# Cross attention of a two-layer decoder on one Trainium2 core: the softmax's bounds and maximum shared out anew between VectorE and GpSimd

## The chip, the cores and the metric

One core of a Trainium2 chip runs the whole program. The metric is the device time of one execution in microseconds; the kernel before takes 1417.9 us, the median of three runs.

## What is computed

A decoder of two layers with layer norm behind each residual. The change touches the cross attention of the second layer (called E in the kernel): 8 sequences (batches) of 256 queries and 256 keys, 16 heads of 16.

```python
attn = jnp.einsum('bhqd,bhkd->bhqk', q, k) * scale
attn = jnp.clip(attn, -CLAMP, CLAMP)
attn = jax.nn.softmax(attn, axis=-1)
attn = jnp.where(jnp.any(jnp.isnan(attn)), jnp.asarray(1.0 / Nkv, attn.dtype), attn)
x = jnp.einsum('bhqk,bhkd->bqhd', attn, v).reshape(B, Nq, Cq)
return x @ Wo + bo
```

The layers are `x = layernorm(x + f(x))`, with f in turn an attention, a similarity with the context and a gated feed-forward net (layer 0), then a linear attention (D), the cross attention above (E) and a mixture of experts (F).

## The kernel before

The program runs in stages: layer 0's attention and similarity (0 to some 250 us), its feed-forward net (to some 640 us), then D and E of layer 1 interleaved (to some 1065 us), the experts (to some 1400 us) and the end. In the stage of D and E, E of one batch runs beside D of later batches; the last two batches' E has no D beside it.

**The order of the work is written out by hand.** `de_items()` (L125) gives each piece of a batch the rounds in which its steps run, and `de_steps(engine)` (L143) sorts them by round and by a priority; the tables `PLACE` (L111) and `LATER` (L118) shift single steps, some of them on one engine only. Every engine goes through its list in order and waits for semaphores on the way, so an instruction that waits holds up all that stands behind it on its engine.

The work of E on one pair of heads is a `PAIR`, 8 for each batch and 64 in all. Each has three steps, spread over rounds:

- step 0: PE multiplies queries by keys (L1240, four matmuls that fill a wide bank of 128x1024 scores, banks 8 and 9 in turn). VectorE takes the maximum of each row (L1857), bounds it above and below (L1859), and in one pass bounds the scores below and subtracts the maximum (L1864). The result goes to `shiftE`, a ring of three.
- step 1: PE transposes `shiftE` (L466, eight matmuls) once VectorE has drained the bank; ScalarE takes the exponential (L1546) into a ring of three that the trace names `staging`; GpSimd bounds these probabilities between 0 and 1 (L718, one pass over 128x1024).
- step 2, for every second pair: PE multiplies probabilities by values (L1261) once GpSimd has counted both pairs.

```python
1252  n, us = b * PAIRS + p, use["E", "s", b, p]
1253  pe.wait_ge(us.drained, us.done)
```

When a batch's eight pairs are through, PE projects the output (L458 to L460 on `eo`). Step 1 of `EFIN` on VectorE adds the residual (L1816), takes the statistics (L478, L483) and a variance (L486); GpSimd raises it to the power of minus one half (`ln_pow`, L492, `lnE_rstd`), and VectorE scales (L497). Later steps of `EFIN` route the tokens to experts (`route`, `slot`), and `SLOTS` scatters each batch's rows to the slots of their experts by eight indirect DMAs from GpSimd's queue (L738, L740).

Three lines of the tables matter here. For all engines `("PAIR", 0)` is put a round later. For GpSimd alone, `("EFIN", 1): -0.5` and `("EFIN", 6): -2` put the layer norm's power and a part of the routing ahead of a pair's step 0 (priority 0) in the same round; on PE and VectorE step 1 of `EFIN` keeps priority 5 and stands at the end of the round. Before the change GpSimd has no work in a pair's step 0.

Of the kernel before, what the change touches and what calls it, by code (L numbers as in the profile page):

```python
# [226 lines left out]
def build(nc, a, out):  # L227
    ctx, mid, early, late = ExitStack(), ExitStack(), ExitStack(), ExitStack()
    first_pieces, dw_scope, part, fpart, cpart = (ExitStack() for _ in range(5))
    with ctx:  # L230
# [9 lines left out]
        def ring(n, make):  # L240
            return [make(i) for i in range(n)]
# [145 lines left out]
        qk_raw, qk_hi = sbp("qk_raw", [P, KC, S]), ring(2, lambda i: sbp(f"qk_hi{i}", [P, KC, S], F32R))  # L387
        qk_lo = [sbp("qk_lo0", [P, KC, S], F32R), ctx_room[1].bitcast(F32R)]
        q_e, k_e = ([x[:, i, :].rearrange("p (j s) -> p j s", j=PAIRS) for i in range(2)] for x in (xt_hi, xt_lo))
        top_e = ring(2, lambda i: sbp(f"topE{i}", [P, 2 * TT]))  # L390
        shift_e = ring(3, lambda i: sbp(f"shiftE{i}", [P, 2 * TT, S]))
        prob_e = [stage_room[:, i * 4 * S:(i + 1) * 4 * S].rearrange("p (i k s) -> p i k s", i=2, k=TT) for i in range(3)]
        xtf = sbp("xtf", [P, KC, S])
# [8 lines left out]
        l_db, l_eb = sem("l_db"), sem("l_eb")  # L402
        s_dwo, s_ew = sem("dwo"), sem("ew")
        s_xb, s_cthi = {k: sem(f"xb_{k}") for k in "DE"}, {k: sem(f"ct_hi_{k}") for k in "DE"}
        s_vone, s_prob = sem("ones"), sem("e_prob")
        s_qkhi, s_qklo, w_qk, l_qk = sem("e_qkhi"), sem("e_qklo"), ring(2, lambda i: sem(f"w_qk{i}")), ring(2, lambda i: sem(f"l_qk{i}"))
        s_rm, s_re, s_rf, s_rb, s_rs, s_sh = (sem(f"r_{n}") for n in ("m", "e", "f", "b", "s", "sh"))
        s_seen, s_slot = sem("r_seen"), sem("r_slot")
# [187 lines left out]
        def pool_program(pool):  # L596
# [92 lines left out]
            for name, step, args in DE["pool"]:  # L689
# [12 lines left out]
                elif name == "EPRE" and step == 0:  # L702
                    context(B + args[0])
                elif name == "EPRE" and step < 3:
                    b, = args
                    n, u = 2 * b + step - 1, use["E", "kq"[step - 1], b]
                    pool.wait_ge(u.drained, u.done)
                    stored(pool, b, step - 1)
                    if n == 1:
                        pool.wait_ge(s_ctx, B)  # L710
                    pool.e.tensor_tensor(qk_lo[step - 1][:, :, :], qk_raw[:, :, :], f(qk_hi[step - 1][:, :, :]),
                                         ALU.subtract).then_inc(s_qklo, 1)
                elif name == "PAIR" and step == 1:
                    b, p = args
                    n, u = b * PAIRS + p, use["E", "p", b, p, 1]
                    pool.wait_ge(u.drained, u.done)
                    pr = prob_e[n % 3].rearrange("p i k s -> p (i k s)")
                    pool.e.tensor_scalar(pr, pr, 1.0, 0.0, ALU.min, ALU.max).then_inc(s_prob, 1)  # L718
                elif name == "EFIN":
                    b, = args  # L720
                    if step == 1:
                        ln_pow(pool, "E", b)
                    elif step == 6 and b < B - 1:
                        one_hot(pool, b)
                        set_shares(pool, b)
                    elif step == 7:
                        if b < B - 1:
                            add_seen(pool, b)
                elif name == "SLOTS":
                    b, = args  # L730
                    pool.wait_ge(w_empty, 16 * (1 + NE))
                    pool.wait_ge(s_slot, b + 1)
                    pool.wait_ge(s_x["E"], b + 1)
                    t = step % TT
                    for j in range(TOPK):
                        at = bass.IndirectOffsetOnAxis(ap=slot[b % 2][:, t, j:j + 1], axis=0)
                        if step < TT:
                            pool.e.indirect_dma_start(x_slots, at, x_tok[:, b * TT + t, :], None).then_inc(w_slots[b % 2], 16)  # L738
                        else:
                            pool.e.indirect_dma_start(slot_codes, at, codes[:, b * TT + t, j:j + 1], None).then_inc(w_codes[b % 2], 16)  # L740
# [212 lines left out]
        def tensor_program(pe):  # L953
# [184 lines left out]
            for name, step, args in DE["pe"]:  # L1138
# [103 lines left out]
                    made.then_inc(u.filled, 1)  # L1242
                elif name == "PAIR" and step == 1:
                    b, p = args
                    n, us = b * PAIRS + p, use["E", "s", b, p]
                    pe.wait_ge(us.drained, us.done)
                    for i in range(2):
                        u = use["E", "p", b, p, i]
                        pe.wait_ge(u.drained, u.turn)
# [3 lines left out]
                elif name == "PAIR" and args[1] % 2:  # L1253
                    b, p = args
                    n, u = b * PAIRS + p, use["E", "a", b, p // 2]
                    pe.wait_ge(use["E", "v", b].drained, use["E", "v", b].done)
                    pe.wait_ge(s_prob, n + 1)
                    pe.wait_ge(u.drained, u.turn)
                    for kt in range(TT):
                        for j in range(4):  # L1260
# [355 lines left out]
        def vector_program(dve):  # L1616
# [206 lines left out]
            for name, step, args in DE["dve"]:  # L1823
# [27 lines left out]
                    values("E", b, v_e[b % 2], ebv, use["E", "a", b - 2, QUADS - 1] if b >= 2 else None)  # L1851
                elif name == "PAIR" and step == 0:
                    b, p = args
                    n, u, top = b * PAIRS + p, use["E", "s", b, p], top_e[p % 2]
                    scores = u.ap[:, :].rearrange("p (m s) -> p m s", s=S)
                    dve.wait_ge(u.filled, u.full)
                    dve.mark(dve.e.tensor_reduce(top[:, :], scores, AX.X, ALU.max))  # L1857
                    dve.wait_own()
                    dve.mark(dve.e.tensor_scalar(top[:, :], top[:, :], lim, -lim, ALU.min, ALU.max))  # L1859
                    dve.wait_own()  # L1860
                    if n >= 3:
                        old = use["E", "p", *divmod(n - 3, PAIRS), 1]
                        dve.wait_ge(old.filled, old.full)
                    dve.e.scalar_tensor_tensor(out=shift_e[n % 3][:, :, :], in0=scores, scalar=-lim,  # L1864
                                               in1=top[:, :, None].to_broadcast([P, 2 * TT, S]), op0=ALU.max,
                                               op1=ALU.subtract).then_inc(u.drained, 1)
                elif name == "EFIN":
                    b, = args
                    finish("E", step, b)
# [262 lines left out]
```

## Time and profile before

| what | value |
|---|---|
| median of three runs | 1417.9 us (1417.04 to 1418.7) |
| span of the profiled execution | 1413.4 us |
| PE busy | 1280.7 us, 91% |
| VectorE busy | 918.6 us, 65% |
| GpSimd busy | 795.5 us, 56% |
| ScalarE busy | 578.2 us, 41% |
| instructions | 23131 |

The profiled execution is known by its span, from its first instruction to its last; the runs' times also hold what lies around it, some 4.5 us. The shares are averages over stages with different limits, so the stage of the change, 700 to 1065 us, is read by itself. In the slices of the page (40 of them, 35.3 us each) PE stands at 9 tenths through the first 27, that is to some 954 us, then at 8, 7 and 6, and VectorE at 8 or 9 from 706 to 1024 us.

### The profile page before, as it was taken

Reading aid. Unit: us, or ns where it says so; the run is one execution under the profiler, and the core shown is the slowest. Engines: PE = TensorE matmul, PEld = TensorE weight load, DVE = VectorE, ACT = ScalarE, POOL = GpSimd, SP = SyncE. Lnnn points to the kernel's source line nnn. Section 1 sums busy time; section 2 is a strip of 40 time slices with the busy share of each in tenths; the row PEclk is TensorE's granted clock in tenths of the full one; section 3 lists DMA queues with packets and bytes.
Section 4 is the critical chain, followed back from the end, with each engine's and each line's share of the span. In section 5 each row is a group of like instructions: output and inputs, shape, how many; then the busy total and the mean of one; then the engine's idle time right before and its main releaser. Section 6 shows DMA issues by size and latency. Waiting matters only on the chain.

```text
span 1413.4 us, 23131 instructions
## 1 busy us (share of the span) xinstructions
PE 1280.7 (91%) x9073; PEld 1091.5 (77%) x9073; DVE 918.6 (65%) x1729; ACT 578.2 (41%) x1172; POOL 795.5 (56%) x761
## 2 busy tenths in 40 slices
PE   6998899999999999999999999998762899999970
PEld 5997688888888888886777767776542899999970
DVE  4756622552272254225688988998864899999966
ACT  3566411121121112113455545544431677777732
POOL 3444566576576666644333454655665348888832
PEclk9998999999999999999999999999985899999995
DMA  6101233233443323321444235444713656666605
GB/s 185 40 12 46 60 103 91 97 120 89 127 127 91 102 75 112 97 66 40 125 126 120 75 89 125 92 107 135 243 34 53 250 205 224 224 232 235 232 21 167
DMA packets 63101, 169.53 MB, mean 120 GB/s; under 512 B 11029, under 2 KB 30735, under 8 KB 55056
## 3 DMA queue, kind: packets, MB, share of 16 engines
q1 hardware_dynamic: 52432, 122.19, 29.3%
q0 software_dynamic: 10560, 45.86, 9.1%
q8 instruction: 72, 1.18, 0.4%
q14 instruction: 37, 0.30, 0.1%
HBM read 138.57 MB, written 33.38 MB: 122 GB/s over the span
## 4 chain that ended last, share of the span: by engine, by line
PE 72%; DVE 15%; issue 4%; POOL 3%; ACT 2%; DMA 2%; SPq 1%; another core or an unknown queue 0%; ACTq 0%; POOLq 0%
PE bank L458 15%; PE bank L460 15%; PE bank L459 15%; PE bank L1345 9%; PE bank L466 5%; PE bank L1104 3%; PE bank L1185 3%; DVE topE L1857 2%; PE bank L1172 2%; DVE shiftE L1864 1%; PE bank L1198 1%; PE bank L1261 1%; DVE topE L1859 1%; DVE aw L1839 1%; DVE x_tok L2025 1%
## 5 line engine op out<-in xcount | busy, mean ns | idle before, releaser
L1728 DVE CAST hid_hi<-bank 128x512 fp32r<-128x512 f32 x96 | 66.4, 691 | 254.9 <-ACT bank L1460 253.8
L600 POOL TENSOR_TENSOR wpiece_lo<-wraw,wpiece_hi 128x1024 fp32r<-128x1024 f32 x88 | 212.3, 2413 | 7.3
L460 PE MATMUL bank<-hid_hi,wpiece_hi 128*128 128x512 f32 x512 | 200.8, 392 | 0.0
L459 PE MATMUL bank<-hid_lo,wpiece_hi 128*128 128x512 f32 x512 | 200.4, 391 | 0.0
L458 PE MATMUL bank<-hid_hi,wpiece_lo 128*128 128x512 f32 x512 | 200.2, 391 | 0.0
L598 POOL TENSOR_SCALAR wpiece_hi<-wraw 128x1024 fp32r<-128x1024 f32 x88 | 94.2, 1071 | 154.6 <-PE bank L460 128.2
L1460 ACT ACTIVATE bank<-bank,ffn_scales 128x512 f32<-128x512 f32 x64 | 42.4, 662 | 304.4 <-PE bank L460 304.4
L458 PEld LDWEIGHTS bank<-hid_hi,wpiece_lo 128*128 128x128 f32 x512 | 96.1, 188 | 21.8 <-DVE hid_lo L1730 0.8
L459 PEld LDWEIGHTS bank<-hid_lo,wpiece_hi 128*128 128x128 f32 x512 | 96.2, 188 | 21.3
L460 PEld LDWEIGHTS bank<-hid_hi,wpiece_hi 128*128 128x128 f32 x512 | 96.2, 188 | 20.6
L458 PE MATMUL bank<-xgT_hi,w_lo 128*128 128x256 f32 x368 | 106.5, 289 | 1.4 <-DVE xgT_lo L1935 1.4
L1609 ACT ACTIVATE bank<-bank,w1raw 128x256 f32<-128x256 f32 x184 | 74.9, 445 | 72.9 <-PE bank L460 72.9
L459 PE MATMUL bank<-xgT_lo,w_hi 128*128 128x256 f32 x368 | 104.3, 283 | 0.0
L460 PE MATMUL bank<-xgT_hi,w_hi 128*128 128x256 f32 x368 | 104.2, 283 | 0.0
L1345 PE MATMUL bank<-w_hi,gh_lo 128*128 128x256 f32 x368 | 102.9, 280 | 0.0
L1345 PE MATMUL bank<-w_hi,gh_hi 128*128 128x256 f32 x368 | 102.4, 278 | 0.0
L1345 PE MATMUL bank<-w_lo,gh_hi 128*128 128x256 f32 x368 | 102.4, 278 | 0.0
L765 POOL TENSOR_TENSOR w_lo<-w2raw,w_hi 128x256 fp32r<-128x256 f32 x92 | 77.3, 856 | 39.3 <-ACT w_hi L1584 38.6
L718 POOL TENSOR_SCALAR staging<-staging 128x1024 f32<-128x1024 f32 x64 | 66.5, 1043 | 58.3 <-ACT staging L1546 58.1
L1546 ACT ACTIVATE staging<-bank 128x512 f32<-128x512 f32 x128 | 69.5, 594 | 43.3 <-PE bank L466 42.7
L466 PE MATMUL bank<-ident,shiftE 128*128 128x128 f32 x512 | 72.3, 284 | 14.5 <-DVE shiftE L1864 12.8
L1857 DVE TENSOR_REDUCE topE<-bank 128x4 f32<-128x1024 f32 x64 | 77.8, 1215 | 6.5 <-PE bank L1240 6.2
(342 smaller groups left out, 3651.7 us busy)
## 6 DMA issues: line engine op xcount, KB each, us to landing
wraw<-in_C_w SPq DMA_DIRECT2D x88, 512.0 KB, 3.6
w2raw<-in_F_w SPq DMA_DIRECT2D x8, 1152.0 KB, 6.7
w1raw<-in_F_w SPq DMA_DIRECT2D x8, 1028.0 KB, 7.3
split_qk<-qk_hi SPq DMA_DIRECT2D x64, 128.0 KB, 3.3
xt_lo<-split_qk SPq DMA_DIRECT2D x8, 1024.0 KB, 5.1
xt_hi<-split_qk SPq DMA_DIRECT2D x8, 1024.0 KB, 5.1
split_qk<-qk_lo SPq DMA_DIRECT2D x32, 128.0 KB
split_qk<-ctx_raw SPq DMA_DIRECT2D x32, 128.0 KB, 2.9
```

What stands on the lines that cost most here:

```text
L458: pe.e.matmul(o, sl, mh, start=start and i == 0, stop=False)
L459: pe.e.matmul(o, sh, ml, start=False, stop=False)
L460: made = pe.e.matmul(o, sh, mh, start=False, stop=stop and i == n - 1)
L466: made = pe.e.transpose(dst, src, ident[0:n, 0:n])
L598: pool.mark(pool.e.tensor_scalar(pair[0], raw, 1.0, 0.0, ALU.mult, ALU.add))
L600: pool.e.tensor_tensor(pair[1], raw, f(pair[0]), ALU.subtract).then_inc(done, 1)
L718: pool.e.tensor_scalar(pr, pr, 1.0, 0.0, ALU.min, ALU.max).then_inc(s_prob, 1)
L765: pool.e.tensor_tensor(w2[n % 6][1][:, 1, :], w2_cols(*divmod(n, NQ))[:, 1, :], f(w2[n % 6][0][:, 1, :]), ALU.subtract).then_inc(s_w2lp, 1)
L1345: made = pe.e.matmul(u.ap[:, t * D:(t + 1) * D], hh[:, i, st], ww[:, i, :], start=fc == 0 and k == 0 and t == 0, stop=fc == FC - 1 and k == 2,
L1546: act.e.activation(prob_e[n % 3][:, i, :, :], u.ap[:, :].rearrange("p (k s) -> p k s", k=TT), ACT.Exp, scale=scale_e).then_inc(u.drained, 1)
L1609: made = act.e.activation(u.ap[:, cols], u.ap[:, cols], ACT.Gelu, bias=w1raw[j % 4][:, c:c + 1])
L1857: dve.mark(dve.e.tensor_reduce(top[:, :], scores, AX.X, ALU.max))
```

## The change

VectorE's three instructions for a pair become four of 128x256, one for each row block. Each bounds the scores from above (the smaller of score and bound), writes them to `shiftE`, and keeps the row's maximum in a column of `topE` as its accumulator output. GpSimd then bounds from below and subtracts the maximum, in place in `shiftE`, with four instructions of 128x256, and signals PE. GpSimd's pass over the probabilities is gone; PE's product with the values waits for ScalarE's exponentials of both pairs. `topE` becomes a ring of three.

```diff
-        top_e = ring(2, lambda i: sbp(f"topE{i}", [P, 2 * TT]))
+        top_e = ring(3, lambda i: sbp(f"topE{i}", [P, 2 * TT]))
@@ GpSimd
-                elif name == "PAIR" and step == 1:
+                elif name == "PAIR" and step == 0:
                     b, p = args
-                    n, u = b * PAIRS + p, use["E", "p", b, p, 1]
+                    n, u = b * PAIRS + p, use["E", "s", b, p]
                     pool.wait_ge(u.drained, u.done)
-                    pr = prob_e[n % 3].rearrange("p i k s -> p (i k s)")
-                    pool.e.tensor_scalar(pr, pr, 1.0, 0.0, ALU.min, ALU.max).then_inc(s_prob, 1)
+                    for m in range(2 * TT):
+                        sh = shift_e[n % 3][:, m, :]
+                        made = pool.e.tensor_scalar(sh, sh, -lim, top_e[n % 3][:, m:m + 1], ALU.max, ALU.subtract)
+                    made.then_inc(s_shift, 1)
@@ PE
-                    n, us = b * PAIRS + p, use["E", "s", b, p]
-                    pe.wait_ge(us.drained, us.done)
+                    n = b * PAIRS + p
+                    pe.wait_ge(s_shift, n + 1)
...
-                    pe.wait_ge(s_prob, n + 1)
+                    for pair in (p - 1, p):
+                        shown = use["E", "p", b, pair, 1]
+                        pe.wait_ge(shown.drained, shown.done)
@@ VectorE
-                    n, u, top = b * PAIRS + p, use["E", "s", b, p], top_e[p % 2]
+                    n, u = b * PAIRS + p, use["E", "s", b, p]
+                    top = top_e[n % 3]
                     scores = u.ap[:, :].rearrange("p (m s) -> p m s", s=S)
                     dve.wait_ge(u.filled, u.full)
-                    dve.mark(dve.e.tensor_reduce(top[:, :], scores, AX.X, ALU.max))
-                    dve.wait_own()
-                    dve.mark(dve.e.tensor_scalar(top[:, :], top[:, :], lim, -lim, ALU.min, ALU.max))
-                    dve.wait_own()
...
-                    dve.e.scalar_tensor_tensor(out=shift_e[n % 3][:, :, :], in0=scores, scalar=-lim,
-                                               in1=top[:, :, None].to_broadcast([P, 2 * TT, S]), op0=ALU.max,
-                                               op1=ALU.subtract).then_inc(u.drained, 1)
+                    for m in range(2 * TT):
+                        made = dve.e.tensor_scalar(shift_e[n % 3][:, m, :], scores[:, m, :], lim, -lim, ALU.min, ALU.max,
+                                                   accum_out=top[:, m:m + 1])
+                    made.then_inc(u.drained, 1)
```

GpSimd's work on a pair moves from the pair's step 1 to its step 0, which the tables place elsewhere in the round. The first place is batch 2's layer norm of E on GpSimd. Before (L718 is the pass over the probabilities of a pair, L492 the layer norm's power, L738 a scatter DMA):

```order
L718 TENSOR_SCALAR staging<-staging 128x1024 [waits drained6]
L492 TENSOR_TENSOR lnE_rstd<-lnE_rstd,minus_half 128x2 [waits lnE_var]
L718 TENSOR_SCALAR staging<-staging 128x1024 [waits drained6] x2
L575 TENSOR_TENSOR seen<-seen,both 128x8 [waits r_b,r_seen,filled4]
L577 TENSOR_TENSOR seen<-seen,both 128x8 [waits own_pool]
L738 DMA x_slots<-x_tok,slot 16384x256 [waits lnE_x,r_slot]
```

and after, the same place (L719 is the subtraction, four for a pair):

```order
L719 TENSOR_SCALAR shiftE<-shiftE,topE 128x256 [waits drained9]
L719 TENSOR_SCALAR shiftE<-shiftE,topE 128x256 x3
L492 TENSOR_TENSOR lnE_rstd<-lnE_rstd,minus_half 128x2 [waits lnE_var]
L719 TENSOR_SCALAR shiftE<-shiftE,topE 128x256 [waits drained9]
L719 TENSOR_SCALAR shiftE<-shiftE,topE 128x256 x3
L719 TENSOR_SCALAR shiftE<-shiftE,topE 128x256 [waits drained8]
L719 TENSOR_SCALAR shiftE<-shiftE,topE 128x256 x3
L575 TENSOR_TENSOR seen<-seen,both 128x8 [waits r_b,r_seen,filled4]
L577 TENSOR_TENSOR seen<-seen,both 128x8 [waits own_pool]
L740 DMA x_slots<-x_tok,slot 16384x256 [waits lnE_x,r_slot]
```

Two pairs' subtractions now stand behind the layer norm's power, which waits for VectorE's variance. On VectorE the first of these two pairs stands ahead of that variance:

```order
L1866 TENSOR_SCALAR shiftE,topE<-bank 128x256 [waits filled5,filled9]
L1866 TENSOR_SCALAR shiftE,topE<-bank 128x256 x3
L1820 TENSOR_TENSOR resid<-bank,x_tok 128x512 [waits xb_E,filled7]
L478 BN_STATS lnE_stats<-resid 128x6 [waits drained7]
L478 BN_STATS lnE_stats<-resid 128x6
L483 BN_AGGR lnE_mv<-lnE_stats 128x2 [waits own_dve]
L483 BN_AGGR lnE_mv<-lnE_stats 128x2
L486 TENSOR_SCALAR lnE_rstd<-lnE_mv 128x2 [waits own_dve]
L1866 TENSOR_SCALAR shiftE,topE<-bank 128x256 [waits filled6,filled9]
L1866 TENSOR_SCALAR shiftE,topE<-bank 128x256 x3
```

VectorE thus finishes with that pair's scores before it turns to the residual, as it did before. The third place is further on in GpSimd's list after the change, at the scatters and the next batch's first pair:

```order
L598 TENSOR_SCALAR ctx_hi<-ctx_raw 96x512 [waits filled5,l_ctx1]
L600 TENSOR_TENSOR ctx_lo<-ctx_raw,ctx_hi 96x512 [waits own_pool]
L740 DMA x_slots<-x_tok,slot 16384x256 x2
L742 DMA slot_codes<-codes,slot 16640x1 x2
L719 TENSOR_SCALAR shiftE<-shiftE,topE 128x256 [waits drained8]
L719 TENSOR_SCALAR shiftE<-shiftE,topE 128x256 x3
```

Before, a pass over probabilities stood behind these four DMAs; now a subtraction does, for which PE's transposes wait. ScalarE's and SP's lists are as they were.

## Rows read from the trace of the kernel before

**Rows 1.** Windows: length, busy PE, PEld, DVE, ACT, POOL, PEclk, DMA.

```profile
750.00:800.00 50.00, 49.84 (x476) 38.15 (x472) 44.48 (x69) 27.17 (x55) 19.90 (x21) 1.00 0.37 104
...
1000.00:1050.00 50.00, 38.18 (x354) 29.23 (x346) 42.99 (x84) 23.30 (x53) 30.51 (x39) 0.96 0.51 185
```

**Rows 2.** What PE waited for, 700 to 950 us (total us, times, longest).

```profile
PE bank L1240 <- DVE shiftE L1864: 2.6, 4, 1.8
```

**Rows 3.** What PE waited for, 950 to 1065 us.

```profile
PE bank L466 <- DVE shiftE L1864: 12.8, 10, 2.3
PE bank L1261 <- POOL staging L718: 4.8, 3, 3.4
```

**Rows 4.** VectorE's groups, 700 to 1065 us (busy us, mean ns | idle before).

```profile
L1864 DVE SCALAR_TENSOR_TENSOR shiftE<-bank,topE 128x1024 f32<-128x1024 f32 x64 | 78.4, 1225 | 2.2
L1857 DVE TENSOR_REDUCE topE<-bank 128x4 f32<-128x1024 f32 x64 | 77.8, 1215 | 6.5 <-PE bank L1240 6.2
...
L1859 DVE TENSOR_SCALAR topE<-topE 128x4 f32<-128x4 f32 x64 | 30.3, 474 | 2.2
...
L1777 DVE TENSOR_TENSOR v_e<-bank,ebv 128x256 f32<-128x256 f32 x16 | 6.0, 413 | 0.0
```

**Rows 5.** GpSimd's groups over the whole span.

```profile
L718 POOL TENSOR_SCALAR staging<-staging 128x1024 f32<-128x1024 f32 x64 | 66.5, 1043 | 58.3 <-ACT staging L1546 58.1
...
L645 POOL TENSOR_SCALAR uT<-vpad,wconv 128x256 f32<-128x256 f32 x16 | 7.5, 482 | 20.8 <-ACT vpad L1371 20.8
```

**Rows 6.** GpSimd's groups, 700 to 1065 us.

```profile
L680 POOL TENSOR_TENSOR x_tok<-x_tok,ebo 128x256 f32<-128x256 f32 x14 | 10.0, 733 | 9.2 <-PE bank L466 6.0 <-remote 3.2
...
L492 POOL TENSOR_TENSOR lnE_rstd<-lnE_rstd,minus_half 128x2 f32<-128x2 f32 x8 | 5.8, 724 | 54.8 <-DVE lnE_rstd L486 54.8
```

**Rows 7.** Timeline, batch 2, end of one batch's output projection.

```profile
870.91 0.48 PE L1240 MATMUL bank<-xt_lo,xt_hi 64*128 64x256 f32 x4
...
875.06 0.28 PE L460 MATMUL bank<-eo_hi,ctxT_E_hi 128*128 128x256 f32 x1
...
876.70 1.09 PE L466 MATMUL bank<-ident,shiftE 128*128 128x128 f32 x8
...
877.17 0.17 DVE L486 TENSOR_SCALAR lnE_rstd<-lnE_mv 128x2 f32<-128x2 f32 x1
...
877.42 0.73 POOL L492 TENSOR_TENSOR lnE_rstd<-lnE_rstd,minus_half 128x2 f32<-128x2 f32 x1 [7.53 <-DVE lnE_rstd L486]
...
878.14 2.04 POOL L718 TENSOR_SCALAR staging<-staging 128x1024 f32<-128x1024 f32 x2
```

**Rows 8.** Timeline of GpSimd, the stretch behind it.

```profile
882.26 1.10 POOL L738 DMA_INDIRECT x_slots<-x_tok,slot  x1 [1.61 <-DVE slot L1921]
...
889.79 1.02 POOL L738 DMA_INDIRECT x_slots<-x_tok,slot  x1 [0.15 <-issue]
...
893.65 0.96 POOL L740 DMA_INDIRECT slot_codes<-codes,slot  x1 [0.30 <-issue]
```

**Rows 9.** Timeline of PE at the same place.

```profile
895.62 1.09 PE L466 MATMUL bank<-ident,shiftE 128*128 128x128 f32 x8
```

**Rows 10.** Window from batch 5's layer norm on GpSimd to batch 6's.

```profile
1009.51:1038.96 29.45, 22.34 (x216) 17.04 (x215) 28.28 (x57) 12.75 (x30) 19.12 (x26) 1.00 0.58 215
```

**Rows 11.** Timeline of PE, 1012 to 1053 us.

```profile
1012.61 1.09 PE L466 MATMUL bank<-ident,shiftE 128*128 128x128 f32 x8 [2.33 <-DVE shiftE L1864]
...
1033.88 1.09 PE L466 MATMUL bank<-ident,shiftE 128*128 128x128 f32 x8 [0.63 <-DVE shiftE L1864]
...
1045.92 1.09 PE L466 MATMUL bank<-ident,shiftE 128*128 128x128 f32 x8
...
1052.49 1.94 PE L1261 MATMUL bank<-staging,v_e 128*32 128x256 f32 x16 [3.45 <-POOL staging L718]
```

**Rows 12.** Windows at one wait of PE and behind it.

```profile
837.00:840.00 3.00, 1.41 (x11) 1.05 (x12) 2.97 (x5) 0.00 (x0) 2.46 (x4) 1.00 0.00 0
840.00:844.00 4.00, 4.00 (x33) 2.58 (x30) 3.61 (x6) 1.36 (x3) 3.36 (x4) 0.57 0.19 66
```

More of the change, by code:

```diff
@@ L404, in build @@
         s_xb, s_cthi = {k: sem(f"xb_{k}") for k in "DE"}, {k: sem(f"ct_hi_{k}") for k in "DE"}
-        s_vone, s_prob = sem("ones"), sem("e_prob")
+        s_vone, s_shift = sem("ones"), sem("e_shift")
         s_qkhi, s_qklo, w_qk, l_qk = sem("e_qkhi"), sem("e_qklo"), ring(2, lambda i: sem(f"w_qk{i}")), ring(2, lambda i: sem(f"l_qk{i}"))
```

## The prediction

> **What bounds the kernel now.** I read the windows of the stage first, then PE's waits in its two parts, and last the timelines at the places where GpSimd's list changes. From 750 to 800 us PE is busy 49.84 of 50 us, VectorE 44.48 and GpSimd 19.90 [rows 1]: PE bounds this part, and in 700 to 950 us it waits for VectorE's shifted scores 2.6 us in all [rows 2]. From 1000 to 1050 us PE falls to 38.18 us, VectorE holds 42.99 and GpSimd 30.51 [rows 1]. There, from 950 to 1065 us, PE waits 12.8 us for shifted scores, ten times, and 4.8 us for GpSimd's pass over the probabilities [rows 3]. So less VectorE work can return at most some 20 us, nearly all of it behind 950 us. GpSimd has room on average; but it works a list in order, and PE now waits for what stands in that list.
>
> **VectorE.** Before, a pair costs 1.215 + 0.474 + 1.225 = 2.9 us [rows 4]. The four new instructions are not in the trace. The nearest row is a 128x256 pass that reads a bank, 413 ns [rows 4]; four of them take 1.65 us, and that is my value. If pipelining shortens them as it does the two of GpSimd's row below, it is less, some 1.3 us; if each needs as much again for its accumulator, 3.3 us. At 1.65 VectorE gains 1.3 us a pair, 80 us of 64 pairs, nearly all of it cover that PE does not need before 950 us.
>
> The bounding of the maxima, L1859, shows a mean of 474 ns for four columns [rows 4], more than the 413 ns of 256 columns, so something seems to hold it up; held like that, a new instruction would take up to twice its 413 ns, which is the upper end above. The Trainium skill, "SBUF — State Buffer", section "Who interferes with whom", has `tensor_scalar` contend with GpSimd for a shared port pair, but not in the form that also writes out its accumulator; by that the new instructions would be free of such holds, which speaks against the fourth rival below. No row here shows the new form.
>
> **GpSimd.** The pass that goes takes 1.043 us [rows 5]. A 128x256 `tensor_scalar` with a column as its scalar takes 482 ns [rows 5]; with a little overlap four take 1.84 us, my value. The bounds are a quarter of the large pass, 0.26 us each or 1.04 a pair, and a 128x256 `tensor_tensor`, 733 ns [rows 6], 2.9 us a pair. In sum GpSimd gains 0.8 us a pair, 51 us in a stage of 365 us, where it is far from full. Added up like that it would be free, and what PE gets back from VectorE would make the kernel faster. The Trainium skill speaks there too: "GPSIMD Engine Reference", section 4.1 "Engine selection", wants elementwise work on VectorE but calls one-input work on GpSimd roughly line rate. The rows agree, 482 against 413 ns; by that alone the move costs next to nothing and the sum would be the faster rival below. My sum differs because of where the work stands.
>
> **The layer norm in front of a pair.** In batch 2, PE's projection ends at 875.34 (875.06 + 0.28), and PE transposes the next pair at 876.70 without a wait [rows 7]. GpSimd runs `lnE_rstd` from 877.42 to 878.15, because VectorE's variance ends at 877.34 [rows 7]. The times of both hang on the end of the projection, so neither gets away from the other. After the change that pair's subtraction stands behind `lnE_rstd`: 878.15 + 1.84 + 0.1 for the semaphore = 880.1, and PE, which works in order and is the bound, waits from 876.70: 3.4 us. GpSimd already sat idle 54.8 us in front of these eight instructions [rows 6]; what it idles over now is PE's work. Batches 0 to 4 have the same place (the last with little D beside it): 5 x 3.4 = **+17.0 us**.
>
> **The scatters in front of a pair.** Behind it GpSimd does a second pair, two counts, and two DMAs that need `slot`, which comes from PE's later matmuls and so also shifts by 3.4: first DMA at 882.26 + 3.4 = 885.7 [rows 8]. Then DMAs at 1.26 us, a subtraction (1.84), two biases and the split of the context (3.4), four more DMAs (5.2; from 889.79 to 894.61 and the gaps around it before [rows 8]) and the subtraction for the next batch's first pair: 885.7 + 2.4 + 1.84 + 3.4 + 5.2 + 1.84 = 900.4. PE wants that pair at 895.62 [rows 9] + 3.4 = 899.0. With the semaphore that is 1.5 us, for batches 1 to 4, which have DMAs of the batch before: **+6.0 us**.
>
> **E without D.** From batch 5's layer norm to batch 6's, 29.45 us, GpSimd is busy 19.12 us [rows 10]. Eight pairs now cost 14.7 in place of 8.3: 25.5, and with 0.3 us between each of eight DMAs 27.9. From the last transposes, at 1033.88 [rows 11], to the layer norm, the end of this window, it is 5.1 us, and no subtraction can use them, as the next stands behind that norm: 27.9 + 0.1 + 5.1 = 33.1, +3.7. PE's own work between some of the pairs adds a little; I take **+4 us**. GpSimd becomes the bound here.
>
> **The tail.** After batch 6's layer norm (from 1038.96) come three subtractions, two counts and two DMAs, 0.73 + 3 x 1.84 + 0.47 + 2.56 + 0.1 = 9.4, so the last transposes start at 1048.4 and not at 1045.92, +2.4; but the last product's 3.45 us wait for the pass over probabilities goes [rows 11]: **-1 us**.
>
> **What goes.** The 2.6 us of [rows 2], and the slow clock behind such a wait: with PE busy 1.41 of 3 us, the granted clock of the next 4 us was 0.57 [rows 12], so part of them at 1.2 GHz in place of 2.4; they cost 4 x 0.43 = 1.7. Of the waits between 950 and 1009 us, 2 us; the others turn into waits for GpSimd. **-6.3 us.**
>
> **What the clock takes.** The new waits are longer than the one of [rows 12]. I price four of them at 1.7 us and take three in four, as the wait of 2.33 us at 1012.61 was followed by transposes at their usual 1.09 us [rows 11]: **+5.1 us.**
>
> Sum: 17.0 + 6.0 + 4 - 1 - 6.3 + 5.1 = +24.8. The profiled span is 1413.4, and the median of the runs lies 4.5 us above it; the difference goes onto the median: **1442.7, I say 1443 us.**
>
> **Rivals.**
>
> *The relief of VectorE decides (faster).* If a GpSimd instruction takes a quarter of the large pass, 0.26 us, a pair costs GpSimd no more than now. The layer norm's wait falls to 2.6 us, 13 in five batches; the scatters cost nothing, the cycle of E alone is PE's (22.34 busy of 29.45 [rows 10]), and PE's waits of 2.6 + 12.8 + 4.8 go with 1.7 of clock: 13 - 21.9 = -9, some 1409 us. It decides below some 0.33 us an instruction. For it: those waits exist; against it: the 482 ns row has the same shape and the same kind of scalar. 0.13.
>
> *It cancels.* Waits that go and waits that come are of one size, 20 and 23 us without the clock; if the new ones lie in part where PE would have waited anyway, nothing is left: 1418. 0.06.
>
> *GpSimd falls behind (slower still).* At 733 ns an instruction a pair takes 2.9 us: 1.06 more: the five norms take 5.3 more, the scatters, with two pairs in a row, 2.1 x 4, and the cycle of E alone 8.5: 1443 + 22 = 1465. The in-place operand and a second operation speak for some of it. 0.11.
>
> *The new VectorE form is no cheaper.* At 3.3 us a pair VectorE stays the bound behind 950 us, and none of the waits goes; with the norms' waits that is 1443 + 6, some 1449. 0.08, within my range.
>
> **How the numbers follow.** My forecast has the remaining 0.62. The range reaches 5 us beyond the faster rival's value, its clock being unsure, and to the slower one's: **1404 to 1466**; half of the second and a part of the first may lie outside, and a tenth for what I have not seen. 0.2% of the time, 2.8 us, is about what a measurement of this kernel can tell. Faster 0.13, the same 0.06, slower 0.62 + 0.11 + 0.08 = 0.81.
>
> **What would show it.** In the profile after: L1866 at some 0.4 us and L719 at some 0.48; a wait of PE's transposes for L719 of 3 to 4 us right after each projection of batches 0 to 4, where `lnE_rstd` still has its idle time in front; a smaller one at the next batch's first pair; VectorE idle in 950 to 1050 us and GpSimd over 40 of 50 there; no wait of L1265 for GpSimd. I am wrong if PE's waits for L719 sum to less than 15 us, or if `lnE_rstd` ends before PE has finished the projection's next work.

## The result and the profile after

The changed kernel takes 1577.7 us (median of four runs), the kernel before 1417.5 beside it. The ratio is put at 1.1175, interval 1.1141 to 1.1209; the two medians alone give 1.113. It is slower, as forecast, but by 160 us, not by 25, and 112 us beyond the range. (The profiled execution is the slowest of the four, 1583.75 us with a span of 1582.0: a run's time holds 1.8 us beside its span, not 4.5, which was the distance between the span of one execution and the median of others.)

The page's busy times and two of its 40 slice lines, and behind them the clock line of the kernel before:

```profile
span 1582.0 us, 23661 instructions
...
PE 1344.3 (85%) x9073; PEld 1139.3 (72%) x9073; DVE 833.1 (53%) x2049; ACT 582.7 (37%) x1172; POOL 1018.8 (64%) x953
...
POOL 4353765765765765347767878688787435888841
PEclk9998999999999999998989787978765599999995
```

```profile
PEclk9998999999999999999999999999985899999995
```

VectorE is 85 us less busy, GpSimd 223 us more. PE has the same 9073 matmuls, and yet 1344.3 busy us in place of 1280.7: they ran more slowly, and the clock line shows why: 8 and less of 10 in most slices from the 19th to the 32nd, where before the fall begins with the 30th, at the end of E. So of 169 us of span 64 are slower matmuls and 105 are time in which PE stood.

The groups that answer to [rows 4] and [rows 5], with VectorE's second row for each accumulator:

```profile
L1866 DVE TENSOR_SCALAR_CACHE_REDUCE shiftE<-bank 128x256 f32<-128x256 f32 x256 | 93.0, 419 | 41.1 <-PE bank L1242 41.1
...
L1866 DVE DVE_READ_ACCUMULATOR shiftE<-bank 128x1 f32 x256 | 21.2, 83 | 0.0
...
L719 POOL TENSOR_SCALAR shiftE<-shiftE,topE 128x256 f32<-128x256 f32 x256 | 288.4, 1140 | 45.0 <-DVE shiftE L1866 43.8
```

VectorE's step is as cheap as priced: the four passes with their reads overlap to 1.45 us, from the first row to the end of the last (2.9 before):

```profile
929.71 0.41 DVE L1866 TENSOR_SCALAR_CACHE_REDUCE shiftE<-bank 128x256 f32<-128x256 f32 x1
...
931.08 0.08 DVE L1866 DVE_READ_ACCUMULATOR shiftE<-bank 128x1 f32 x1
```

GpSimd's instruction is not: 1140 ns, where I had 482 and an upper end of 733. A pair costs 4.5 us there, not 1.84. What PE waited for from 690 to 1230 us, in the place of [rows 2] and [rows 3] (the two largest rows):

```profile
PE bank L466 <- POOL shiftE L719: 130.3, 41, 6.1
PE bank L1242 <- DMA xt_hi<-split_qk: 1.7, 1, 1.7
```

No wait for VectorE's scores is left, none for GpSimd at the product with the values (L1265), and 130.3 us stand at the transposes. The place of [rows 7], batch 2's layer norm on GpSimd (the two lists of a timeline, all engines and GpSimd alone):

```profile
933.47 0.28 PE L460 MATMUL bank<-eo_hi,ctxT_E_hi 128*128 128x256 f32 x1
...
935.58 0.17 DVE L486 TENSOR_SCALAR lnE_rstd<-lnE_mv 128x2 f32<-128x2 f32 x1
...
941.13 1.97 PE L466 MATMUL bank<-ident,shiftE 128*128 128x128 f32 x8 [5.95 <-POOL shiftE L719]
```

```profile
935.83 0.72 POOL L492 TENSOR_TENSOR lnE_rstd<-lnE_rstd,minus_half 128x2 f32<-128x2 f32 x1 [5.91 <-DVE lnE_rstd L486]
936.57 8.98 POOL L719 TENSOR_SCALAR shiftE<-shiftE,topE 128x256 f32<-128x256 f32 x8
```

It is the wait that was forecast, in its place: GpSimd idles 5.91 us in front of the norm, and two pairs stand behind it. It is 5.95 us long and not 3.4, as the subtraction that PE wants takes 4.5. The transposes then take 1.97 us in place of 1.09. Windows from this norm to batch 3's, from batch 5's to batch 6's (the place of [rows 10]), and around the wait (as in [rows 12]); columns as in [rows 1]. Behind them stands batch 3's norm in the kernel before, where batch 2's is at 877.42:

```profile
935.83:1007.60 71.77, 55.48 (x449) 41.61 (x449) 32.52 (x123) 26.10 (x53) 55.02 (x60) 0.83 0.36 73
1139.15:1199.00 59.85, 35.79 (x213) 27.89 (x213) 18.55 (x97) 13.51 (x28) 47.06 (x51) 0.69 0.18 71
937.00:941.13 4.13, 0.00 (x1) 0.01 (x1) 0.14 (x2) 0.00 (x0) 4.13 (x5) 0.66 0.00 0
941.13:945.00 3.87, 3.87 (x20) 2.95 (x24) 0.28 (x1) 1.19 (x2) 3.87 (x4) 0.50 0.00 0
945.00:949.00 4.00, 4.00 (x44) 3.37 (x37) 2.34 (x9) 1.36 (x3) 2.23 (x5) 0.98 0.19 66
```

```profile
925.03 0.73 POOL L492 TENSOR_TENSOR lnE_rstd<-lnE_rstd,minus_half 128x2 f32<-128x2 f32 x1 [7.53 <-DVE lnE_rstd L486]
```

A batch takes 71.8 us (47.6 before), one of E alone 59.9 (29.45 before). PE was busy for 0.00 us of the last 4.13 us of the wait; the 3.87 us behind it run at a granted clock of 0.50, that is at 1.2 GHz, and the next 4 us are at 0.98. GpSimd is not full on average, 55 of 72 us: the time follows the chain of a pair, PE, VectorE, GpSimd, PE. In the chain of work that ended last, the page gives GpSimd 20% of the span in place of 3, and 13 of these 20 to L719.

### The profile page after: what moved, and what is told of

Its sections match the earlier page's. It is cut to its first block, busy times and chain, and to the rows that moved or that the text cites. A ratio compares the mean times of both kernels' runs of the same rounds, so it can differ in the third digit from the quotient of the medians.

```text
span 1582.0 us, 23661 instructions
## 1 busy us (share of the span) xinstructions
PE 1344.3 (85%) x9073; PEld 1139.3 (72%) x9073; DVE 833.1 (53%) x2049; ACT 582.7 (37%) x1172; POOL 1018.8 (64%) x953
## 4 chain that ended last, share of the span: by engine, by line
PE 61%; POOL 20%; DVE 8%; issue 6%; DMA 2%; ACT 2%; SPq 1%; POOLq 0%; ACTq 0%
PE bank L458 13%; PE bank L460 13%; POOL shiftE L719 13%; PE bank L459 13%; PE bank L1349 8%; PE bank L466 4%; PE bank L1106 3%; POOL x_slots L740 2%; PE bank L1187 2%; PE bank L1174 1%; POOL slot_codes L742 1%; PE bank L1200 1%; DVE x_tok L2027 1%; DVE shiftE L1866 1%; POOL x_tok L680 1%
## 5 line engine op out<-in xcount | busy, mean ns | idle before, releaser
L719 POOL TENSOR_SCALAR shiftE<-shiftE,topE 128x256 f32<-128x256 f32 x256 | 288.4, 1140 | 45.0 <-DVE shiftE L1866 43.8
L466 PE MATMUL bank<-ident,shiftE 128*128 128x128 f32 x512 | 95.1, 346 | 130.3 <-POOL shiftE L719 130.3
L466 PEld LDWEIGHTS bank<-ident,shiftE 128*128 128x128 f32 x512 | 75.5, 178 | 143.3 <-POOL shiftE L719 139.9
L1866 DVE TENSOR_SCALAR_CACHE_REDUCE shiftE<-bank 128x256 f32<-128x256 f32 x256 | 93.0, 419 | 41.1 <-PE bank L1242 41.1
L1843 DVE TENSOR_TENSOR aw<-bank,mask_d 128x768 f32<-128x768 f32 x64 | 61.2, 956 | 89.8 <-PE bank L1187 88.5
```

What stands on the lines that cost most here:

```text
L466: made = pe.e.transpose(dst, src, ident[0:n, 0:n])
L719: made = pool.e.tensor_scalar(sh, sh, -lim, top_e[n % 3][:, m:m + 1], ALU.max, ALU.subtract)
L1843: dve.e.tensor_tensor(aw[n % 4][:, :, :], u.ap[:, :].rearrange("p (g s) -> p g s", g=2)[:, :, 0:3 * P], mask_d[:, None, :].to_broadcast([P ...
L1866: made = dve.e.tensor_scalar(shift_e[n % 3][:, m, :], scores[:, m, :], lim, -lim, ALU.min, ALU.max, accum_out=top[:, m:m + 1])
```

## The experiments

My theory after the result: GpSimd's price is the greater part (from 1.84 to 4.5 us a pair), the place in its list the smaller. Rivals: the place and the new chain alone cost it, at any price; or the price is that of the place (in-place data, neighbours on VectorE and the DMAs).

### What sets the price

Eighteen forms on spare data, in front of the stage, in the kernel before:

```diff
+            pool.mark(pool.e.tensor_scalar(trial[:, 0:S], trial[:, S:2 * S], -lim, col, ALU.max, ALU.subtract))
+            pool.wait_own()
...
+            pool.mark(pool.e.tensor_scalar(trial[:, 0:S], trial[:, S:2 * S], lim, -lim, ALU.min, ALU.max))
+            pool.wait_own()
```

> The kernel before, with eighteen GpSimd tensor_scalar instructions of 128x256 on spare data, each waited for, put in front of the stage of D and E, and one 128x1024 tensor_tensor with a broadcast column; nothing is computed with their results. Theory 1 (the pair of operations sets the price): maximum with a number and then subtraction of a column takes 1.14 us here too, in place or not, while one operation alone, or two with numbers only, takes under 0.5 us. Theory 2 (in place): only the in-place form takes 1.14 us, the same form into another tile under 0.5. Theory 3 (the neighbours: VectorE and the DMAs hold GpSimd up in the changed kernel): all forms of two operations take under 0.5 us here, where VectorE is nearly idle. The broadcast subtraction of 128x1024 takes some 2.4 us, as the two-input passes of that size elsewhere in this kernel.

The timeline of GpSimd there (start, us). L689 is the change's form, L691 the same in place, L695 subtraction of a column alone, L699 maximum and subtraction with numbers, L705 times a number plus a column, L715 times a column times a number (the form of [rows 5]), L719 the two bounds, L721 maximum and addition of a column, L729 the broadcast:

```profile
642.95 1.15 POOL L689 TENSOR_SCALAR shiftE<-shiftE 128x256 f32<-128x256 f32 x1
644.21 1.14 POOL L691 TENSOR_SCALAR shiftE<-shiftE 128x256 f32<-128x256 f32 x1
...
646.70 0.93 POOL L695 TENSOR_SCALAR shiftE<-shiftE 128x256 f32<-128x256 f32 x1
...
648.98 1.07 POOL L699 TENSOR_SCALAR shiftE<-shiftE 128x256 f32<-128x256 f32 x1
...
652.43 0.48 POOL L705 TENSOR_SCALAR shiftE<-shiftE 128x256 f32<-128x256 f32 x1
...
656.59 0.48 POOL L715 TENSOR_SCALAR shiftE<-shiftE 128x256 f32<-128x256 f32 x1
...
658.17 0.40 POOL L719 TENSOR_SCALAR shiftE<-shiftE 128x256 f32<-128x256 f32 x1
658.68 1.14 POOL L721 TENSOR_SCALAR shiftE<-shiftE 128x256 f32<-128x256 f32 x1
...
662.21 1.89 POOL L729 TENSOR_TENSOR shiftE<-shiftE,topE 128x1024 f32<-128x1024 f32 x1
```

Place, neighbours and in-place data change nothing (1.15 and 1.14 here, 1.14 in the changed kernel). The pair of operations does. Of the forms tried only multiply and multiply, multiply and add, and minimum and maximum took 0.40 to 0.56 us; every other pair took 1.07 to 1.16. Why these pairs are fast is not shown. My first theory missed in two things. One operation alone is no cheaper class: it took 0.85 (L709, L711, with a number) to 0.93 us (with a column). Nor are two operations with numbers: (maximum, subtract) took 1.07 us, (minimum, maximum) 0.40. The broadcast took 1.89, less than the 2.4 expected.

### The price at half: one pass, and a fast pair

```diff
-                    for m in range(2 * TT):
-                        sh = shift_e[n % 3][:, m, :]
-                        made = pool.e.tensor_scalar(sh, sh, -lim, top_e[n % 3][:, m:m + 1], ALU.max, ALU.subtract)
-                    made.then_inc(s_shift, 1)
+                    sh = shift_e[n % 3][:, :, :]
+                    pool.e.tensor_tensor(sh, sh, top_e[n % 3][:, :, None].to_broadcast([P, 2 * TT, S]),
+                                         ALU.subtract).then_inc(s_shift, 1)
```

> The changed kernel, with GpSimd's four subtractions of a pair replaced by one 128x1024 tensor_tensor with the column broadcast; the bound from below is left out, which this input never reaches. Theory 1 (GpSimd's price of 4.5 us a pair makes the loss): the pass takes some 2.4 us, 2.1 less a pair, and the time falls from 1578 to 1450 to 1465, which is the place of the work at a price of 2.4. Rival (the chain from VectorE through GpSimd to PE and its place in the list make the loss, at any price): it stays above 1530. If the broadcast form is dearer than 4 us, it tells nothing of either.

Measured: 1466.8 us, ratio 1.037 (1.0344 to 1.0395), 2 us above the theory's range and far from the rival's; the pass took 1.89 us. Its pass is also one instruction in place of four, so this run alone does not tell the price of the operations from the count. Then four instructions again, in a fast pair:

```diff
-                        made = dve.e.tensor_scalar(shift_e[n % 3][:, m, :], scores[:, m, :], lim, -lim, ALU.min, ALU.max,
+                        made = dve.e.tensor_scalar(shift_e[n % 3][:, m, :], scores[:, m, :], -1.0, lim, ALU.mult, ALU.min,
@@
-                        made = pool.e.tensor_scalar(sh, sh, -lim, top_e[n % 3][:, m:m + 1], ALU.max, ALU.subtract)
+                        made = pool.e.tensor_scalar(sh, sh, -1.0, top_e[n % 3][:, m:m + 1], ALU.mult, ALU.add)
```

> The changed kernel in a form of the same number of instructions: VectorE multiplies by -1 and keeps the minimum, GpSimd multiplies by -1 and adds that minimum, one of the three pairs of operations that took some 0.5 us among the single prices; the bounds are left out. Theory (the pair of operations sets the price, the price the greater part of the loss): L719 falls from 1.14 to 0.48 us in its place in the kernel, and the time to that of the one-pass kernel, 1455 to 1480, as a pair costs 1.84 in place of 1.89 us. Rival (four instructions with a column each cost as much as they did, because of the place): L719 above 0.9 us, time above 1540.

Measured: 1461.7 us, ratio 1.0335 (1.0305 to 1.0365), with L719 at 477 ns (its group of 690 to 1130 us):

```profile
L719 POOL TENSOR_SCALAR shiftE<-shiftE,topE 128x256 f32<-128x256 f32 x256 | 118.2, 477 | 64.8 <-DVE shiftE L1866 64.2
```

The theory holds: same place, same count, VectorE's passes at 419 ns as in the changed kernel, and 116 of the 160 us are gone with the pairs of operations. But this is the price that my sum assumed, and against the runs of the kernel before on the same chip it gives +48, the one pass +52, where the sum gave +25. The one-pass kernel shows where the rest lies. Its busy times, PE's waits from 690 us on, and windows at the first norm:

```profile
span 1466.6 us, 23469 instructions
...
PE 1308.4 (89%) x9073; PEld 1112.0 (76%) x9073; DVE 840.4 (57%) x2049; ACT 580.3 (40%) x1172; POOL 850.1 (58%) x761
```

```profile
PE bank L466 <- POOL shiftE L718: 47.3, 22, 4.9
```

```profile
782.00 1.97 PE L466 MATMUL bank<-ident,shiftE 128*128 128x128 f32 x8 [3.28 <-POOL shiftE L718]
834.87 1.71 PE L466 MATMUL bank<-ident,shiftE 128*128 128x128 f32 x8 [3.30 <-POOL shiftE L718]
```

```profile
778.70:782.00 3.30, 0.02 (x2) 0.00 (x1) 1.92 (x12) 0.04 (x1) 2.63 (x3) 0.78 0.08 21
782.00:786.00 4.00, 4.00 (x24) 3.04 (x28) 0.40 (x1) 1.19 (x2) 1.80 (x1) 0.50 0.00 0
786.00:790.00 4.00, 4.00 (x40) 3.09 (x32) 1.68 (x5) 1.36 (x3) 0.00 (x0) 0.82 0.17 56
```

The norm's wait is 3.3 us (forecast 3.4). Span +53.2 splits into 27.7 of PE's busy time and 25.5 of standing. The forecast had 21.4 for the standing (all terms but the clock's) and only 3.4 for the clock. One such wait costs 4 x 0.50 + 4 x 0.18 = 2.7 us of slow clock here, not 1.7 three times in four, and there are more of them: 22 waits, where I priced the clock of four.

Two more places of this kernel: the next batch's first pair, at the scatters that follow batch 1's norm, and the window from batch 5's norm to batch 6's:

```profile
857.65 1.09 PE L466 MATMUL bank<-ident,shiftE 128*128 128x128 f32 x8 [2.24 <-POOL shiftE L718]
```

```profile
1051.97:1092.74 40.77, 28.27 (x213) 22.61 (x213) 19.58 (x97) 13.19 (x28) 25.85 (x26) 0.79 0.41 155
```

E of one batch alone takes 40.8 us in place of 29.45 [rows 10]. Of the 11.3 us more, 5.4 are time in which PE stands (12.5 in place of 7.1) and 5.9 are slower matmuls, at a clock of 0.79 in place of 1.00. GpSimd is busy for 25.85 of the 40.77 us, so it is not full there either.

### The place in the list

In both kernels the layer norm's power goes behind the pair:

```diff
-    "pool": {("EFIN", 1): -0.5, ("EFIN", 6): -2},
+    "pool": {("EFIN", 1): 0.25, ("EFIN", 6): -2},
```

> The one-pass kernel, with the layer norm's power of E put behind the pair's subtraction in the same round of GpSimd's list (0.25 in place of -0.5 in the table). Theory (a wait of 3.3 us stands at each of seven layer norms, and the slow clock behind it costs as much again): the waits of 3.3 us go, the granted clock comes back to 0.95 or more from 0.84 to 0.89, and the time falls from 1467 by 23 for the waits and 15 to 25 for the clock, to 1415 to 1432. Rival (GpSimd's list is too full, the waits move to the next pair): above 1450.

Measured: 1435.9 us, ratio 1.0157 (1.014 to 1.0174), 31 less than without. Between the two profiled executions the span falls by 37.9 us, of which 15.5 are PE's busy time (1292.9 in place of 1308.4): the slow clock goes with the waits. The expectation of 1415 to 1432 was missed by 4: the waits at the norms of the batches with D are gone, but those of E alone only moved, and 30.9 us of waits are left:

```profile
PE bank L466 <- POOL shiftE L718: 30.9, 19, 4.9
```

> The changed kernel as it is, at 1.14 us an instruction, with the layer norm's power of E behind the pair's subtraction, as in the one-pass kernel's variant. Theory (price and place both count): the waits of 5.9 us at seven layer norms shrink to some 2 to 3 us, as GpSimd begins 3 us earlier; with the clock 1525 to 1555. Rival (at this price GpSimd is behind at every pair and the place does not matter): 1568 or more.

Measured: 1538.9 us, ratio 1.0881 (1.0847 to 1.0914): 39 less than the changed kernel, inside what the theory said. Price and place both count. Whether the place costs more at the high price (39 against 31 us) is not shown: measured from the kernel before beside each run, it is 35 against 30.

The scatters' place, in the kernel with the fast pair and the later norm:

```diff
 LATER = {
+    "pool": {("SLOTS", 2): 1},
```

> The kernel with the fast pair of operations (1.84 us a pair on GpSimd), with the layer norm's power behind the pair's subtraction, and with two of the four scatters that stood in a row put a round later on GpSimd's list, so that a subtraction stands between them. The bounds are left out, as in the fast form. Theory (place sets the rest of the loss: the scatters' place costs some 2 us of waiting and 2 us of slow clock in batches 1 to 4, and the stretch of E without D is GpSimd's): the two places with 1.5 to 2.3 us of waiting go or shrink below 1, the time falls below the 1436 of the one-pass kernel with the later norm by 8 to 15, to 1418 to 1428. Rival (GpSimd's sum in E without D is the rest of the loss): 1430 to 1438.

Measured: 1430.3 us, ratio 1.0126 (1.0104 to 1.0148), which is the rival's number. The theory's mechanism is there all the same: at the next batch's first pair PE waits 0.51, 0.51 and 0.50 us, where it waited 2.26, 2.25 and 1.32 in the one-pass kernel with the later norm:

```profile
849.52 1.09 PE L467 MATMUL bank<-ident,shiftE 128*128 128x128 f32 x8 [0.51 <-POOL shiftE L720]
```

No run has the fast pair and the later norm without this step, so the 6 us between the two kernels hold both. Its four runs lie from 1420 to 1435, and the profiled one, the fastest, has a span of 1418.4, so it says less than the others. The norms on GpSimd in that execution, batches 4 to 7, and behind them batch 7's in the kernel before:

```profile
969.39 0.72 POOL L493 TENSOR_TENSOR lnE_rstd<-lnE_rstd,minus_half 128x2 f32<-128x2 f32 x1 [0.52 <-DVE lnE_rstd L487]
1010.36 0.72 POOL L493 TENSOR_TENSOR lnE_rstd<-lnE_rstd,minus_half 128x2 f32<-128x2 f32 x1 [1.89 <-DVE lnE_rstd L487]
1044.55 0.73 POOL L493 TENSOR_TENSOR lnE_rstd<-lnE_rstd,minus_half 128x2 f32<-128x2 f32 x1 [1.56 <-DVE lnE_rstd L487]
1070.10 0.72 POOL L493 TENSOR_TENSOR lnE_rstd<-lnE_rstd,minus_half 128x2 f32<-128x2 f32 x1 [7.17 <-DVE lnE_rstd L487]
```

```profile
1064.40 0.73 POOL L492 TENSOR_TENSOR lnE_rstd<-lnE_rstd,minus_half 128x2 f32<-128x2 f32 x1 [7.53 <-DVE lnE_rstd L486]
```

Batch 5's norm is at 1010.36, against 1009.51 before (where the window of [rows 10] begins): in this execution, with price and place mended, all of E beside D loses less than 1 us against the kernel before. From batch 5's to batch 7's it is 59.7 us, against 54.9: what is left of the loss against that kernel lies in E alone. But the changed kernels also gain from the pass that is gone, and the next section shows that this gain hides a loss beside D.

### What the split could give, and what the removed pass was worth

```diff
-                elif name == "PAIR" and step == 0:
-                    b, p = args
-                    n, u = b * PAIRS + p, use["E", "s", b, p]
-                    pool.wait_ge(u.drained, u.done)
...
-                    made.then_inc(s_shift, 1)
@@
-                    pe.wait_ge(s_shift, n + 1)
+                    pe.wait_ge(us.drained, us.done)
```

> The changed kernel without GpSimd's step: the bound from below and the subtraction of the maximum are left out, and PE's transposes wait for VectorE. VectorE's four instructions with their accumulator reads stay. It shows what the new split could give at most, if GpSimd's part cost nothing. Theory (VectorE's old step was the bound behind 950 us): no wait for shifted scores, and 1385 to 1400, as much as or a little less than the kernel before without the pass over probabilities (1399). Rival (VectorE's relief is worth nothing, PE bounds all): 1405 to 1415.

Measured: 1396.7 us, ratio 0.9875 (0.9856 to 0.9895): the ceiling of this split, subtraction for nothing. The same place of the kernel before, with only the pass over the probabilities taken out:

```diff
-                    pool.e.tensor_scalar(pr, pr, 1.0, 0.0, ALU.min, ALU.max).then_inc(s_prob, 1)
@@
-                    pe.wait_ge(s_prob, n + 1)
+                    for pair in (p - 1, p):
+                        shown = use["E", "p", b, pair, 1]
+                        pe.wait_ge(shown.drained, shown.done)
```

> The kernel before, without GpSimd's pass over the probabilities (PE's product with the values waits for ScalarE, as in the changed kernel); VectorE's work is as before. The bounds at 0 and 1 are left out, which an exponential of a number that is at most zero keeps by itself. Theory (the pass was on the path only in the tail and at two more places, 4.8 us): 1409 to 1413. Rival (VectorE's waits take the place): 1416 to 1419. It would be 5 us more in gain, 1404 to 1408, if VectorE's small bounding, held up while that pass runs, is on the path behind 950 us.

Measured: 1398.6 us, ratio 0.9891 (0.9867 to 0.9914). It beats both kernels, by more than expected (1404 to 1413). So nearly all that the split could give lies in leaving out that pass; VectorE's relief is worth some 2 us on top, no more than a measurement can tell. The norms of batches 5 and 7 on GpSimd in the kernel without the pass:

```profile
1000.72 0.73 POOL L492 TENSOR_TENSOR lnE_rstd<-lnE_rstd,minus_half 128x2 f32<-128x2 f32 x1 [6.42 <-DVE lnE_rstd L486]
...
1053.45 0.73 POOL L492 TENSOR_TENSOR lnE_rstd<-lnE_rstd,minus_half 128x2 f32<-128x2 f32 x1 [3.99 <-DVE lnE_rstd L486]
```

By these two profiles, the kernel with the spread scatters is 9.6 us later than this one at batch 5's norm and 16.6 us later at batch 7's: more than half of what the subtraction still costs lies beside D, and against the kernel before the missing pass pays for it. In the same profile VectorE's small bounding of the maxima falls to 201 ns on average, from 474 in [rows 4] (in that trace the median of the 64 is 180 ns and the longest takes 2.94 us, so the mean is that of a minority that is held):

```profile
L1855 DVE TENSOR_SCALAR topE<-topE 128x4 f32<-128x4 f32 x64 | 12.8, 201 | 2.2
```

Whether the 16 us come from there was tried by leaving that bounding out and the pass in:

```diff
-                    dve.mark(dve.e.tensor_scalar(top[:, :], top[:, :], lim, -lim, ALU.min, ALU.max))
-                    dve.wait_own()
```

> The kernel before, with VectorE's bounding of the maxima (L1859, 128x4) and its wait left out; this input never reaches the bounds. GpSimd's pass over the probabilities stays. Theory (the 16 us that leaving out that pass gives come in good part from VectorE, whose small instruction is held while GpSimd runs: 30.3 us before, 12.8 without the pass): 1403 to 1409. Rival (they come from PE's waits for the pass itself, above all 3.45 us in the tail, with the clock behind them): 1412 to 1415, as only the 0.47 us of some ten waits go.

Measured: 1411.1 us, ratio 0.9973 (0.9954 to 0.9992): 4 us less, nearer to the rival. Of PE's waits for the pass the last one stays:

```profile
PE bank L1261 <- POOL staging L718: 4.3, 1, 4.3
```

So VectorE's held instruction accounts for at most about a quarter of the 16 us: by the interval for 1 to 7 us, and the run leaves out the instruction's own time too. That the rest are PE's waits for the pass and the slow clock behind them fits. In the profile without the pass those waits, 4.8 us, are gone, the waits for VectorE's scores are 9.9 in place of 12.8 us, and PE is 3.4 us less busy (1277.3 in place of 1280.7). How the 16 us divide was not taken apart further. Last, the subtraction on VectorE:

```diff
+                    dve.wait_ge(u.drained, u.done)
+                    for m in range(2 * TT):
+                        sh = shift_e[n % 3][:, m, :]
+                        made = dve.e.tensor_scalar(sh, sh, -lim, top[:, m:m + 1], ALU.max, ALU.subtract)
+                    made.then_inc(s_shift, 1)
```

> The changed kernel, with the four instructions (maximum with a number, then subtraction of a column) on VectorE behind its first four; GpSimd has neither them nor the pass over probabilities. VectorE's first four take 1.47 us with their accumulator reads in the changed kernel; the second four read and write SBUF, at 0.15 to 0.42 us each 0.6 to 1.7 us: 2.1 to 3.2 a pair against 2.9 before. Theory 1 (GpSimd's instruction made the loss): the 160 us are gone whatever the second four cost, 1395 to 1420. Rival (the accumulator form or PE's later start makes a good part of the loss): above 1450.

Measured: 1412.9 us, ratio 0.9979 (0.9957 to 1.0). The 160 us are gone, so neither the accumulator form nor PE's other waits made them. The very form that takes GpSimd 1140 ns takes VectorE 406 on average:

```profile
L1864 DVE TENSOR_SCALAR shiftE<-shiftE,topE 128x256 f32<-128x256 f32 x256 | 87.9, 406 | 2.3
```

A pair then costs VectorE 201.7 / 64 = 3.2 us by its three rows (92.8 + 87.9 + 21.0), against 2.9. It fits that what the missing pass gives is spent on that: PE's waits for the shifted scores, 9.9 us without the pass, are 16.9 here:

```profile
PE bank L466 <- DVE shiftE L1864: 16.9, 14, 2.7
```

## Why the prediction was wrong

**GpSimd's price: wrong, and most of the error.** The step that failed is "A 128x256 `tensor_scalar` with a column as its scalar takes 482 ns", and from it "four take 1.84 us, my value", with 733 ns as the upper end. The row had the shape and the kind of scalar, but two multiplications. The change's pair, maximum and subtraction, takes 1140 ns wherever it stands. With the fast pair in its place, at the price that I assumed, the time is 1461.7 us: 116 us lower, and inside the range. The upper end came from a two-input pass and bounded nothing. The Trainium skill's rule that I weighed there ("GPSIMD Engine Reference", section 4.1 "Engine selection": one-input work is roughly line rate) holds for the fast pairs, 477 against VectorE's 419 ns, and fails for this one, 1140 against 406. Its other half, elementwise work on VectorE, was the better advice.

**The layer norm in front of a pair: right.** 3.3 us measured at 1.89 us a pair, 3.4 forecast at 1.84; 5.95 at 4.5, which is 3.3 and the 2.6 that four dearer instructions add. In the one-pass kernel the five norms of batches 0 to 4 sum to 16.5 us (forecast 17.0). Batches 5 and 6 have the same wait, which the forecast held within E alone.

**The scatters: right. E alone: right in place, not in what bounds it.** In the one-pass kernel the next batch's first pair waited 2.2, 2.2 and 1.3 us behind the norms of batches 1 to 3 (forecast 1.5 in each of four batches). PE stood still 25.5 us longer in all, forecast 21.4. From batch 5's norm to batch 6's I forecast 3.7 us more; it is 11.3, of which 5.4 are standing and the rest is the clock. "GpSimd becomes the bound here" is not what the trace shows: it idles for 14.9 of the 40.8 us, where I gave it 5.1 between the last subtraction and the norm, and the wait goes round the chain of a pair.

**The clock: mis-sized by a factor of eight.** "I price four of them at 1.7 us and take three in four": at the assumed price PE's busy time rose by 27.7 us, where the step with what went had 3.4; in the changed kernel by 63.6. Each of the seven waits of 3.3 us at the norms of the one-pass kernel was followed by 4 us at a granted clock of 0.50 to 0.59, and waits came again and again, 22 in the one, 41 in the other (the short ones among them cost less), not three times. The view of [rows 11], from which I took the wait that cost nothing, also has one of the same length with slow transposes behind it:

```profile
1042.06 1.97 PE L466 MATMUL bank<-ident,shiftE 128*128 128x128 f32 x8 [2.33 <-DVE shiftE L1864]
```

**VectorE: right.** Four instructions with their reads take 1.45 us from first to last in the trace (forecast 1.65), PE no longer waits for its scores, and it idles. What that was worth was overrated in the faster rival: some 2 us beside the removed pass.

**The removed pass: underrated.** Its waits summed to 4.8 us [rows 3], and I counted 3.45 of them. Taken out alone it gives 16. So the move itself costs more than its +48 us at the assumed price show: against the kernel without the pass (1398.6) it is 63 us, and a part of my miss was covered by a gain that I had not priced.

**The rivals.** "GpSimd falls behind" had the mechanism and, at 733 ns, too low a price; from its own slope (22 us for 0.27 us an instruction) 1140 ns would have given 1443 + 22 x 0.68 / 0.27, some 1498; the measured 80 beyond it were not in any case of mine, and the slow clock (64 us of PE's busy time, 3.4 of them in my sum) is the greater part of them.

## What to carry to other kernels

Take the price of an instruction from a row with the same pair of operations, not only with the same shape: on GpSimd here the pair decided between 0.48 and 1.14 us, and multiplying by -1 and adding did the work of a subtraction at the low price. When work moves to another step, read its new place in the list of its engine; what an idle engine waits for becomes a wait of whoever needs the work behind it. And where PE is the bound, count a wait of PE twice, once as it stands and once for the slow clock that followed it here.

## What was not expected of the hardware

On GpSimd a single operation can be dearer than two: subtraction of a column alone took 0.93 us at 128x256, times a number plus a column 0.48. A broadcast two-input pass over 128x1024 took 1.89 us, where passes of that size with two full inputs take 2.41 here. An accumulator output costs VectorE a second row of 83 ns. Its 128x4 bounding took 474 ns on average beside GpSimd's pass and 201 without; the Trainium skill, "SBUF — State Buffer", section "Who interferes with whom", has the two engines share a port pair in such a case, and the new accumulator form, 402 to 426 ns beside GpSimd at work, shows no such hold, as that section says. It also reads a bank and not SBUF, and no run here tells the two apart.
